# Value products behind the next scores, in-place sum of head halves, and transposes pair by pair in a fused attention kernel

### What is the reference?

```python
h = relu(layernorm(x))                                  # x: (32, 256, 512)
def attn(q, k, v, mask):                                # 8 heads of 64
    s = where(mask[:, None] > 0, einsum('bhid,bhjd->bhij', q, k) * SCALE, -inf)
    return einsum('bhij,bhjd->bhid', softmax(s), v)
edge = ln(attn(lin(h, q1), lin(h, k1), lin(h, v1), adj.T) + h)
node = ln(h + attn(lin(h, q2), lin(edge, k2), lin(edge, v2), adj))
out  = x + ln(node + lin(gelu(lin(node, w1)), w2))
```

### Which lines change?

On TensorE the value products of a quad's second pair move from the quad's end to behind the scores of the next quad (or into `project` or `drain`). The transposes of the exponentials go pair by pair instead of pass by pass. On ScalarE the copy across of the second pair moves from ahead of the exponentials to behind the second of them, and it writes into `heads_t`, where the sum is made in place; `heads_part` is gone. On VectorE the sum of a quad's first pair moves from the quad's end to behind the maxima of the next quad.

```diff
     def heads_across(self, act, h, p):
         act.wait_ge(self.s_pv, h.head0 + 2 * p + 2)
-        at_least(act, self.s_heads_t, pair)
+        at_least(act, self.s_rows_ps, pair - 1)
         for a in range(2):
-            last = act.activation(self.heads_part[own, :], self.heads_ps[p % 2][other, a * N:(a + 1) * N], ACT.Copy)
+            last = act.activation(self.heads_t[p % 2][own, :], self.heads_ps[p % 2][other, a * N:(a + 1) * N], ACT.Copy)
     def heads_sum(self, dve, h, p):
         dve.wait_ge(self.s_heads_part, pair + 1)
-        at_least(dve, self.s_rows_ps, pair - 1)
         for a in range(2):
             last = dve.tensor_tensor(self.heads_t[p % 2][own, :], self.heads_ps[p % 2][own, a * N:(a + 1) * N],
-                                     self.heads_part[own, :], ALU.add)
+                                     self.heads_t[p % 2][own, :], ALU.add)
...
# TensorE
-            def transpose_probs(h, q, own):
-                for p in (2 * q, 2 * q + 1):
-                    if own:
-                        pe_eng.wait_ge(s_first_rows, h.pos * PAIRS + p + 1)
-                    else:
-                        pe_eng.wait_ge(s_exp, h.head0 + 2 * p + 2)
+            def transpose_probs(h, p, own):
+                if own:
+                    pe_eng.wait_ge(s_first_rows, h.pos * PAIRS + p + 1)
+                else:
+                    pe_eng.wait_ge(s_exp, h.head0 + 2 * p + 2)
...
             def half(h):
                 for q in range(QUADS):
                     scores(h, 2 * q)
                     scores(h, 2 * q + 1)
+                    if q:
+                        weigh_values(h, 2 * q - 1)
+                    elif h.before is not None and not h.after_project:
+                        weigh_values(h.before, PAIRS - 1)
...
-                    for own in range(2):
-                        transpose_probs(h, q, own)
-                        if q or h.before is not None:
-                            late.transpose_heads_halves(pe_eng, h if q else h.before, (2 * q - 2) % PAIRS, own)
+                    ended = h if q else h.before
+                    transpose_probs(h, 2 * q, 0)
+                    if ended is not None:
+                        late.transpose_heads_halves(pe_eng, ended, (2 * q - 2) % PAIRS, 0)
+                    transpose_probs(h, 2 * q, 1)
+                    transpose_probs(h, 2 * q + 1, 0)
+                    if ended is not None:
+                        late.transpose_heads_halves(pe_eng, ended, (2 * q - 2) % PAIRS, 1)
+                    transpose_probs(h, 2 * q + 1, 1)
                     side_pieces(h, q, 1)
...
                     weigh_values(h, 2 * q)
                     side_pieces(h, q, 2)
-                    weigh_values(h, 2 * q + 1)
...
# ScalarE
             def half(h):
                 for q in range(QUADS):
-                    if q == 0 and h.before is not None:
-                        late.heads_across(act, h.before, PAIRS - 1)
-                    elif q:
-                        late.heads_across(act, h, 2 * q - 1)
...
                     for u in range(q * QUAD, (q + 1) * QUAD):
                         exps(h, u)
+                        if u % QUAD == 1 and q:
+                            late.heads_across(act, h, 2 * q - 1)
+                        elif u % QUAD == 1 and h.before is not None:
+                            late.heads_across(act, h.before, PAIRS - 1)
...
# VectorE
                     for u in range(q * QUAD, (q + 1) * QUAD):
                         maxima(h, u)
                     ended = h if q else h.before
                     if ended is not None:
+                        late.heads_sum(dve, ended, (2 * q - 2) % PAIRS)
                         late.heads_sum(dve, ended, (2 * q - 1) % PAIRS)
...
                     side_splits(h, q, 2)
-                    late.heads_sum(dve, h, 2 * q)
```

More of the change, by code:

```diff
@@ L179, in __init__ @@
         self.is_last_edges = att == 1 and batch == B - 1
+        self.after_project = self.is_last or (att == 2 and batch == 0)
         self.pieces = END_PIECES if self.is_before_last else LAST_PIECES if self.is_last else \
@@ L275, in __init__ @@
                    for i, n in enumerate(("q2_hi", "q2_lo", "k2_hi", "k2_lo"))]
-        self.heads_part, self.heads_t = sb("heads_part", [P, N]), [sb(f"heads_t{i}", [P, N]) for i in range(2)]
+        self.heads_t = [sb(f"heads_t{i}", [P, N]) for i in range(2)]
         self.ident = sb("ident", [P, P])
@@ L571, in schedule @@
             do_half(second)
-            do_project(second.side)
+            do_project(second, second.side)
             for k in range(B - 2):
@@ L578, in schedule @@
             do_half(end)
-            do_project(end.side)
+            do_project(end, end.side)
             last = last_half(end)
@@ L667, in setup, with project @@
                 store_pe(1, 1)
-            def project(side):
+            def project(h, side):
                 if side.batch == 0:
@@ L924, in scores @@
                 last.then_inc(s_scores, 1)
-            def transpose_probs(h, q, own):
-                for p in (2 * q, 2 * q + 1):
-                    if own:
-                        pe_eng.wait_ge(s_first_rows, h.pos * PAIRS + p + 1)
-                    else:
-                        pe_eng.wait_ge(s_exp, h.head0 + 2 * p + 2)
[L935 to L945, removed]
+            def transpose_probs(h, p, own):
[3 more added lines that the diff above has]
+                    pe_eng.wait_ge(s_exp, h.head0 + 2 * p + 2)
+                for j in range(NT):
+                    for t in range(NT):
+                        for a in range(2):
+                            u, half_rows = (2 * p + (a ^ own)) % QUAD, slice(a * HD, (a + 1) * HD)
+                            first = j * N + t * P + a * HD
+                            last = tr(quad_ps[u][:, first:first + HD],
+                                      probs[half_rows, u, t, j * P:(j + 1) * P], ident[half_rows, half_rows])
+                if own:
+                    last.then_inc(s_probs_t, 2)
+                else:
+                    last.then_inc(s_first_rows, 1)
             def weigh_values(h, p):
@@ L997, in setup, with project @@
                         side_piece(side, n, 1)
-            def project(side):
+            def project(h, side):
+                weigh_values(h, PAIRS - 1)
                 if side.batch == 0:
@@ L1036, in half @@
                     side_pieces(h, q, 2)
-                    weigh_values(h, 2 * q + 1)
             def drain(h):
-                pass
+                weigh_values(h, PAIRS - 1)
             schedule(setup, project, half, drain)
@@ L1677, in setup @@
             def setup():
+                late.heads_sum(dve, last_rows, PAIRS - 2)
                 late.heads_sum(dve, last_rows, PAIRS - 1)
```

### What does the profiler show before the change?

One profiled execution on the slowest core, in us unless ns is written; L12 is line 12 of the kernel. 1 busy time (PEld: TensorE's weight loads), 2 busy tenths in 40 slices (PEclk: granted clock), 3 DMA queues, 4 the chain that ended last, 5 costly groups with the idle time before them and its releaser, 6 DMA issues. The chain is left out here.

```text
span 3301.1 us, 66534 instructions
## 1 busy us (share of the span) xinstructions
PE 3214.6 (97%) x24140; PEld 2821.5 (85%) x24140; DVE 2266.7 (69%) x5751; ACT 1507.4 (46%) x4141; POOL 1486.1 (45%) x1130
## 2 busy tenths in 40 slices
PE   7999999999999999999999799999999999999998
PEld 7898988989999889888999688888888888888886
DVE  6788888888888888888888754444444444444444
ACT  5666666676766666666766621111111111111111
POOL 1455555565555555565555333333333333333334
PEclk9999999999999999999999899999999999999999
DMA  3222223223323223223322241111111111111110
GB/s 123 60 73 75 75 75 81 71 75 80 76 72 77 69 74 81 72 75 79 77 72 69 77 141 51 52 52 51 51 51 51 51 40 35 40 46 41 51 52 26
DMA packets 521809, 217.82 MB, mean 66 GB/s; under 512 B 385472, under 2 KB 465344, under 8 KB 521536
## 3 DMA queue, kind: packets, MB, share of 16 engines
q1 hardware_dynamic: 521536, 214.24, 24.3%
HBM read 148.14 MB, written 66.06 MB: 65 GB/s over the span
## 5 line engine op out<-in xcount | busy, mean ns | idle before, releaser
L853 PE MATMUL proj_ps<-matrices 128*128 128x256 f32 (+1 forms) x2560 | 808.1, 316 | 8.5 <-DVE matrices L1184 4.1
L854 PE MATMUL proj_ps<-matrices 128*128 128x256 f32 (+1 forms) x2560 | 781.0, 305 | 0.0
L855 PE MATMUL proj_ps<-matrices 128*128 128x256 f32 (+1 forms) x2560 | 779.5, 304 | 0.0
L1650 ACT ACTIVATE hid<-hid_ps,b_c 128x512 f32<-128x512 f32 x256 | 176.6, 690 | 1157.7 <-PE hid_ps L1593 1157.7
L1691 DVE CAST hid_hi<-hid 128x512 fp32r<-128x512 f32 x256 | 156.3, 611 | 713.6 <-ACT hid L1650 713.6
L853 PEld LDWEIGHTS proj_ps<-matrices 128*128 128x128 f32 x2560 | 488.4, 191 | 51.2 <-issue 10.0
L1072 ACT ACTIVATE probs<-quad_ps,neg_max 128x256 f32<-128x256 f32 x1024 | 468.6, 484 | 87.2 <-DVE neg_max L1210 78.2
L855 PEld LDWEIGHTS proj_ps<-matrices 128*128 128x128 f32 x2560 | 489.2, 191 | 21.6
L854 PEld LDWEIGHTS proj_ps<-matrices 128*128 128x128 f32 x2560 | 489.4, 191 | 15.7
L1210 DVE CUSTOM_DVE_ANT_0 quad_ps<-quad_ps,mask 128x256 f32<-128x256 f32 x1024 | 402.0, 458 | 12.7 <-PE quad_ps L922 9.0
L1591 PE MATMUL hid_ps<-z_t_hi,matrices 128*128 128x512 f32 x1024 | 399.6, 390 | 3.2 <-PEq L430 2.6
(11 more groups left out here) (139 smaller groups left out, 6553.8 us busy)
## 6 DMA issues: line engine op xcount, KB each, us to landing
pe<-x SPq DMA_DIRECT2D x32, 512.0 KB, 3.6
pe_rows<-pe SPq DMA_DIRECT2D x32, 512.0 KB, 2.8
pe_again<-pe_rows SPq DMA_DIRECT2D x32, 512.0 KB, 4.0
node_rows<-rows SPq DMA_DIRECT2D x64, 256.0 KB, 2.9
z_blocks<-node_rows SPq DMA_DIRECT2D x64, 256.0 KB, 4.2
z<-node_rows SPq DMA_DIRECT2D x16, 1024.0 KB, 6.8
xr<-x SPq DMA_DIRECT2D x16, 1024.0 KB, 8.5
out<-xr SPq DMA_DIRECT2D x64, 256.0 KB, 2.0
```

The lines of the kernel that those rows point to most:

```text
L853: mm(out, stat_hi, mov_hi, start=first, stop=False)
L854: mm(out, stat_hi, mov_lo, start=False, stop=False)
L855: return mm(out, stat_lo, mov_hi, start=False, stop=last)
```

### How fast was the old version?

| | us |
|---|---|
| median of three runs (lowest, highest) | 3310.95 (3308.97, 3313.49) |
| profiled execution, its own time | 3302.87 |
| its span from first to last instruction | 3301.1 |
| TensorE matmuls busy | 3214.6 (97%) |
| VectorE busy | 2266.7 (69%) |
| ScalarE busy | 1507.4 (46%) |
| TensorE busy, 0 to 60 us | 44.13 |
| TensorE busy, 60 to 140 us | 73.55 |
| TensorE busy, 140 to 1800 us | 1628.51 |
| TensorE busy, 1800 to 1860 us | 50.78 |
| TensorE busy, 1860 to 3301 us | 1417.62 |

### What was predicted before the run?

TensorE was taken to bound the attention part, busy 1,628.5 of 1,660 us; the feed-forward part would not change. The sum was 3,311 - 26 - 2 + 22 = 3,305 us, with a range of 3,282 to 3,328 us.

### What happened to the run time?

New time over old: 1.0091, so slower.

| us | before | changed |
|---|---|---|
| median (lowest to highest), 6 runs each | 3310.69 (3308.28 to 3317.09) | 3341.27 (3339.3 to 3346.3) |
| ratio, 95% interval | | 1.0091 (1.0078 to 1.0104) |
| profiled span | 3301.1 | 3338.4 |
| VectorE's wait for the edge blocks, 200 to 1,800 us | 7.2 | 50.5 |

What follows compares the result with a forecast made beforehand.

Steps and rivals of the forecast that it cites:

- 28 us fewer waits of TensorE for the exponentials: TensorE's attention part: 26 of 30.5 us of waits behind the exponentials removed, and 2 us more at the edges.
- self-waits: TensorE's second transpose pass waits for its own first: 85 to 125 ns, twice in each of 128 groups; 22 us taken.
- The step that failed: ScalarE's copy across, 0.77 us, stands between second and third exponential, so the fourth ends hardly earlier than before.
- 26 of 30.5 us of waits: TensorE between 200 and 1,800 us: the relaxed order removes 26 us of the transposes' waits behind the exponentials.
- Moving the value products behind the next scores: TensorE: scores of the next four heads run ahead of a pair's eight value products, which take 0.96 us.
- The sum behind the maxima: VectorE: the sum of a pair, 0.85 us, no longer delays the maxima.
- The strongest way to a slower kernel: Both self-waits cost the full 125 ns, 32 us, and a third of the exponential waits stays: 3,323 us.

### Why was the prediction wrong?

I forecast 3,305 us, a little faster, with a range of 3,282 to 3,328: 28 us fewer waits of TensorE for the exponentials against 22 us of self-waits, in which a second pass of transposes waits for TensorE's own first pass. Measured were 3341.27 against 3310.69 us, 0.9% slower.

**The main cause is the place of ScalarE's copy across**, between the exponentials of the second and the third head, in one group of four: the late group, the first four heads of a half of the edge attention, whose maxima wait until VectorE has turned the edge blocks that a DMA reloads. With that copy alone put back ahead of the exponentials the changed kernel took 3301.5 us instead of 3341.3. With the value products also at their old place, the same step took the kernel from 3350.7 to 3287.8 us. The copy acts twice, as the traces of this second pair of kernels show (medians, counted from the first scores of the half of the node attention before). Behind the same maxima the last exponential ends 0.9 us later (5.56 us after the maxima start, against 4.62). And in the half of the node attention, where ScalarE then splits the transposed exponentials later, the rows of the ended half are written later (10.23 against 9.73 us). A serial chain hangs on those rows: residual, moments, normalisation, store, reload as edge blocks, VectorE's turn of the blocks, the maxima of the late group. Those maxima start 1.1 us later (31.01 against 29.90 us), and then the copy delays their last exponential once more. Of the 1.1 us the rows bring 0.5 us. The rest arises between them and the landing of the reload, which in some repetitions comes late: the last DMA was issued 16.7 us or more after the rows in 6 of 27 repetitions, against 1 of 27 with the copy back, and in the others mostly 15.4 us after them. Why is not shown.

**The step that failed** was that the last exponential of a group would end hardly later than before although the copy's 0.77 us now stood ahead of it, so that the sum held no price for the copy and 26 of 30.5 us of waits were removed. I had checked it on one group, the second of a half of the node attention, which no turn of blocks precedes; there it holds, and the period of those groups went from 14.09 to 14.01 us. In the late group the maxima wait for the blocks, so earlier scores cannot bring them forward, and the copy, which used to run while ScalarE waited for those maxima anyway, cost its full time. There the last exponential ended 2.4 us later (37.39 against 35.02 us after the first scores of the half before), while the moved value products fill only 0.96 us of that, and the period went from 14.90 to 15.99 us. TensorE's waits for exponentials fell to 8.8 us, but its new wait for the summed heads was 22.4 us, 31.2 us together, and VectorE's wait for edge blocks went from 7.2 to 50.5 us. With blocks loaded early from the input rows, so that they no longer waited for the rows of the ended half, the changed kernel took 3287.7 us and the kernel before 3295.3: outside this chain the change loses nothing.

**Moving the value products behind the next scores** was meant to bring the scores 0.96 us ahead. It did, but it shifted the ended half's rows, and so the blocks, back by nearly as much against the scores: the rows come 11.11 us after the first scores with the move and 10.23 without. With the copy between the exponentials the move makes no difference that can be told (ratios to the kernel before 1.0091 with it and 1.0113 without, intervals overlap); with the copy ahead of them it costs 14 us (3301.5 against 3287.8).

**The self-waits** of TensorE I had estimated at 85 to 125 ns each. The waits themselves measure 102 ns (162 ns from the last small transpose to the next one, against 60 ns), but the pair of transposes after it takes 108 ns instead of 60. So each costs 0.15 us, 0.30 us for each group of four heads that had no other wait: 1.54 us of transposes against 1.24. One group of the changed kernel (timeline, TensorE):

```profile
815.60 0.46 PE L940 MATMUL quad_ps<-ident,probs 64*128 64x64 f32 x8
815.90 0.29 PE L351 MATMUL heads_ps<-ident,heads_t 64*128 64x64 f32 x4
816.12 0.71 PE L940 MATMUL quad_ps<-ident,probs 64*128 64x64 f32 x16
816.67 0.29 PE L351 MATMUL heads_ps<-ident,heads_t 64*128 64x64 f32 x4
816.90 0.46 PE L940 MATMUL quad_ps<-ident,probs 64*128 64x64 f32 x8
```

Four small transposes take 0.12 us, and the next pass starts 0.22 and 0.23 us behind them. In the Trainium skill, "Perfetto Trace Analysis", section "Tensor Engine Instruction (MATMUL, LD_WEIGHTS)", a matmul's semaphore goes out only once PSUM has acknowledged the write, later than the modelled end that a profile shows; the trace agrees in that a pass that follows its own first pass too closely stands still, and that costs 0.10 us each time here. The gross price, 128 x 0.30 = 38 us, is above my 22 us: I had taken the lower bound for the wait and left out the slow restart. But net the order pays: with it alone in the kernel before, the waits for exponentials fell from 30.5 to 1.7 us and the kernel took 3296.7 us, 15 us less, of which the profiled executions show 5. With the transposes pass by pass again, the changed kernel took 3348.0 us, no gain. This order was a good part of the change.

**The sum behind the maxima** I had read correctly as far as the maxima go: with the first pair's sum at its old place, the changed kernel took 3383.8 us, and the maxima of the second groups started 0.9 us later. What I had put at nothing is that both sums of the late group now follow its late maxima. TensorE waits for them, 22.4 us in all, and still 13.4 us with the copy put back.

**The clock** added a part that I had not counted: about 10 us, worked out in the last section.

The strongest way to a slower kernel that I named, self-waits at full price and a third of the waits left, came to 3,323 us and is not what happened: the copy was in neither sum.

Why the copy at its new place costs 63 us in one kernel and 40 in the other (58 and 36 us by the ratios to the kernel before) is told in the main by the chain. The late group's last transpose comes 1.49 and 1.06 us later, which makes 46 and 33 us in 31 pairs of halves. Between the executions that were profiled the copy costs 50 us (3338.0 against 3287.7) and 41 us (3340.25 against 3299.33), and the lower clock covers the 4 and 8 us left: 13.7 and 23.9 us more at half speed, an estimated 6 and 10 us. The 3338.0 us lie 12.7 us under that kernel's median. Its other three executions have no trace, but their mean granted clock was 0.986 to 0.988 instead of 0.991, which is an estimated 11 us.

### What carries over to other kernels?

A step is free only in those repetitions in which it stands in a gap of its engine. Before moving it, check every class of repetition, above all the one whose start waits for a DMA or for a chain that closes from the previous half. Moving an engine's work earlier gains nothing where what it waits for hangs, through other engines, on work that the same move pushes back. And a wait that changes its name at the critical engine, from exponentials to summed heads, has not been removed: follow both to the event that makes them late.

### What did the runs show of the hardware?

TensorE's granted clock fell in the changed kernel's attention part and hardly in the kernel before. By the records of the granted clock, it stood at 0.5 of full speed (1.2 instead of 2.4 GHz) for 27.3 us in seven stretches between 200 and 1,800 us, against 3.4 us in one. In these stretches the products of 256 columns start 0.213 us apart, elsewhere 0.120 us, so 44% of such a stretch is lost: an estimated (27.3 - 3.4) x 0.44 = 10 us. Over the whole span 72.4 and 54.5 us ran at half speed, which by the same working makes 8 us.

Each of the seven stretches began 2.1 to 3.8 us after the start of a gap of 1.5 to 1.7 us between matmul starts in a late group. Five other such gaps had none behind them, and in the kernel before only one of six gaps of 1.3 us or more had. The kernels without a gap of 1.3 us in this part (pair-by-pair order alone, early blocks in either kernel, value products and copy back) had no such stretch at all. Two products in one of the stretches (timeline, TensorE):

```profile
1255.11 0.41 PE L856 MATMUL proj_ps<-matrices 128*128 128x256 f32 x1
1255.32 0.41 PE L854 MATMUL proj_ps<-matrices 128*128 128x256 f32 x1
```

Busy time by stretch of the changed kernel, TensorE only, around one of them:

```profile
1240.00:1250.00 10.00, 8.63 (x85) 1.00 0.33 52
1250.00:1262.00 12.00, 11.37 (x101) 0.72 0.39 97
```

The first window holds a late group's wait at full clock, the second the fall to a mean of 0.72. In the Trainium skill, "TensorE: Matmul & The Clock Gate", section "Part 1: The HAM clock gate (the "warmup" mystery)", low speed is the default state and activity releases it; the trace agrees with that direction, since the clock came back in each of the seven cases while the matmuls ran on without such a gap.

A semaphore wait of TensorE costs more than its length: after each of the two self-waits the first pair of transposes took 108 instead of 60 ns. The same 108 ns follow the wait for the exponentials in the kernel before.
